# Three transfers per factor stack, short idle products around the first update, and chunk 0's x_high on VectorE

## The chip, the cores and the metric

The kernel runs on one core of a Trainium2 chip. The metric is the device time of one execution in microseconds (us), as a median over several runs. A profile is one further execution, and carries its own time and a span from the first to the last recorded instruction.

## The reference

For 32 batches, 512 rows and 512 features each, with rank-16 factors u (used on both sides) and one shared weight matrix W:

```python
z1 = jnp.einsum('bfi,bir->bfr', x, v[:, 0]) / inch      # v = u = fside, inch = 512
z = jnp.einsum('bfr,bor->bfo', z1, u[:, 0]) / r         # r = 16
y = jnp.einsum('bfi,oi->bfo', x, W) + fc_bias + z + b   # b = cond, per batch
return x + gelu(y, approximate=False)
```

All arrays are float32. Per batch this is one 512x512x512 product with the weight matrix W + u u^T / 8192, then a bias, an exact GELU and the residual.

## The kernel before

The program forms one weight matrix per batch. TensorE makes the rank-16 update u u^T into PSUM (`update`), VectorE scales it and adds W (`full_w`), and both the weights and x are split in two parts that TensorE multiplies at its float32r rate: a high part (`w_high`, `x_high`, a rounding copy on ScalarE) and a low part (`w_low`, `x_low`, the difference, on VectorE). A batch is then three products, high by high, high by low and low by high, summed in PSUM (`y`), 96 matmuls of 64 rows by 512 columns in four phases (`halves`, line 488; the matmul is line 485). ScalarE applies the GELU with the bias (line 309), VectorE adds x (line 414), and SyncE (SP) stores.

The batches go in 8 groups of 4 (`UNROLL`). The first and the last group are written out, the six in between are a hardware loop (`groups`, line 139). The order on each engine is the order in which its block is written; engines meet through counting semaphores. SP's queue is first in, first out: in the step of a batch it issues the stacks of the batch three ahead, then two stores, then a load of x.

The factors go through the same split. `f_parts` holds, for each group, 64 partitions (4 batches by 16 ranks) with three rows of 512 values: row 2 is the loaded value, row 0 its high part (`split_factors`, ScalarE, line 255), row 1 the low part (`low_factors`, VectorE, line 367). For the product u u^T of one batch, DMAs copy these rows into a stack, `f_stack` (`stack_factors`, line 181): four blocks of 16 partitions, each with a left side 0 and a right side 1, namely high-high, high-low, low-high and low-low. One matmul over the 64 stacked partitions gives the sum of the four (`rank_update`, line 561). Most stacks are copied twice, for the upper and the lower half of the partitions. A copy takes five DMAs, so a batch takes ten. The stack of batch 1 is one copy alone, and its last two DMAs are issued from ScalarE's queue (line 290).

The first batch has a path of its own. `WARM_UPS` idle products on zeros (line 585) run while the first transfers are under way. `first_update_edges` (line 549) makes the update for chunk 0 in two halves of 256 columns as soon as 16 rows of factors (`f_first`) have arrived. `full_edges` (line 358) turns each half into weights on VectorE, ScalarE makes x_high and the two halves of w_high (`high_pieces`, line 275), and TensorE goes through the four chunks of the first batch piece by piece (`piece`, line 512), with the updates for chunks 1 to 3 (`first_update`, line 556) and for batch 1 (`rank_update`) in between.

Of the kernel before, what the change touches and what calls it, by code (L numbers as in the profile page):

```python
# [26 lines left out]
P = 128  # L27
# [3 lines left out]
def cond_residual_kernel(nc, x_t, x_first, w_t, factors, cond, fc_bias, out_t):  # L31
# [13 lines left out]
    TILE = P // TILES  # L45
    PART_DMAS = 5
    ACT_PARTS = 3
    HALF = CHUNKS // 2
    PIECEWISE = 1
    WARM_UPS = 3  # L50
    EDGE = FEATURES // 2
# [7 lines left out]
    with ctx:  # L59
        def sb(name, shape, dt):  # L60
            return ctx.enter_context(nc.sbuf_tensor(name, shape, dt))
# [25 lines left out]

        idle = sb("idle", [P, ROWS], mybir.dt.bfloat16)
        idle_gelu = sb("idle_gelu", [P, 1], fp32)
# [13 lines left out]
        f_high_ready = sem("f_high_ready")  # L103
        f_low_ready = sem("f_low_ready")
        stack_zeroed = sem("stack_zeroed")
        stacked = [sem(f"stacked{s}") for s in range(SLOTS)]
# [73 lines left out]

        def stack_factors(engine, t, j, first=0, last=PART_DMAS):

            parts = f_parts[j * RANK:(j + 1) * RANK, bass.ds(t, 1), :, :].rearrange("r a h i -> r (a h) i")
            slot = j % SLOTS
            high, low = parts[:, 0:1, :], parts[:, 1:2, :]
            blocks = ((0, slice(0, 2), high.to_broadcast([RANK, 2, FEATURES])), (1, slice(0, 2), parts[:, 0:2, :]),
                      (2, slice(0, 1), low), (2, slice(1, 2), high),
                      (3, slice(0, 2), low.to_broadcast([RANK, 2, FEATURES])))
            for copy in range(1 if in_whole(t, j) else TILES):
                row = copy * TILE  # L190
                for g, sides, pair in blocks[first:last]:
                    engine.dma_start(f_stack[slot][row + g * RANK:row + (g + 1) * RANK, sides, :].bitcast(fp32),
                                     pair).then_inc(stacked[slot], 16)

# [3 lines left out]
        def _(sp):  # L198
# [11 lines left out]

            sp.wait_ge(f_low_ready, 1)
            stack_factors(sp, 0, 1, last=ACT_PARTS)
            load_x(sp, 0, 1)
# [4 lines left out]
            def step(t, j):  # L218
# [3 lines left out]
                if not (last_group and j >= UNROLL - 3):  # L222
                    t3, j3 = t + (j + 3) // UNROLL, (j + 3) % UNROLL

                    sp.wait_ge(update_ready, made(b + 1))
                    stack_factors(sp, t3, j3)
# [7 lines left out]
                for n, part in enumerate(parts):  # L234

                    sp.wait_ge(result_ready, 2 * b + n + 1)
                    store(sp, t, j, part)
                if j == 0 and not last_group:

                    sp.wait_ge(f_low_ready, t + 2)  # L240
                if not last_group:
# [9 lines left out]
        def _(act):  # L251
            def split_factors(t):

                act.wait_ge(f_loaded[t if isinstance(t, int) and t < 2 else 2], 16)
                nc.scalar.activation(f_parts[:, bass.ds(t, 1), 0, :].bitcast(fp32r),  # L255
                                     f_parts[:, bass.ds(t, 1), 2, :], ACT.Copy).then_inc(f_high_ready, 1)

            def split_x(t, j):
# [16 lines left out]
            def high_pieces(b, c):  # L275

                if b == 0:
                    act.wait_ge(x_first_loaded[c], 16)
                else:
                    act.wait_ge(x_loaded[b], 16)  # L280
                nc.scalar.activation(x_high[b][:, c, :], x_in[b][:, c, :], ACT.Copy).then_inc(x_high_ready, 1)  # L281
                rest = 0
# [5 lines left out]
                if b == 0 and c == 1:  # L288
                    act.wait_ge(f_low_ready, 1)
                    stack_factors(act, 0, 1, first=ACT_PARTS)  # L290
                act.wait_ge(full_w_ready, CHUNKS * b + c + 1)
# [28 lines left out]
            def step(t, j):  # L320
# [8 lines left out]
                if piecewise(tn, jn):  # L329
                    for c in range(CHUNKS // 2):  # L330
                        high_pieces(b + 1, c)
                elif not is_last(t, j):
                    split_x(tn, jn)
                    split_w(tn, jn)
                for m in range(CHUNKS if is_whole(t, j) else TILES):
                    gelu(t, j, m)
# [12 lines left out]
        def _(dve):  # L349
# [8 lines left out]
            def full_edges():  # L358

                dve.wait_ge(w_loaded[0], 16)  # L360
                dve.wait_ge(edge_update_ready, 1)
                full_weights(slice(0, 1), 0, EDGE, edge_full_w_ready)
                dve.wait_ge(update_ready, 1)
                nc.vector.scalar_tensor_tensor(full_w[:, 0, EDGE:FEATURES], y[CHUNKS - 1][:, EDGE:FEATURES], UPDATE_SCALE,
# [51 lines left out]
            def finish_previous(t, j):  # L416

                if not is_first(t, j):
                    add_x(*previous_batch(t, j), slice(HALF, CHUNKS))
                if j == 1 and not (isinstance(t, int) and t == GROUPS - 1):  # L420
                    low_factors(t + 1)

            def step(t, j):
# [12 lines left out]
                elif not is_last(t, j):  # L436


# [27 lines left out]
        def _(pe):  # L466
# [117 lines left out]
            for _ in range(WARM_UPS):  # L584
                nc.tensor.matmul(y[0][:, :], idle[:, 0:P], idle[:, :], start=True, stop=True)

            pe.wait_ge(f_first_zeroed, 2)
            pe.wait_ge(f_first_loaded, 16)
            first_update_edges()
            for c in range(CHUNKS):  # L590
                piece(0, c)
# [67 lines left out]
```

## Time and profile before

| | |
|---|---|
| median of 3 runs | 379.91 us (379.0, 379.91, 380.24) |
| the profiled execution | 379.44 us |
| its span | 377.6 us |
| TensorE busy in the span | 371.4 us (98%) |
| VectorE / ScalarE busy | 298.0 us (79%) / 203.9 us (54%) |
| DMA, mean over the span | 226 GB/s |

The span begins with the first recorded instruction and ends with the last, and 1.84 us of the execution's time lie around it. A row of the timeline gives start, duration, engine, source line, operation and tile, the shapes and the count of merged instructions, and in brackets the idle time before it with what ended it. Matmuls overlap at their ends, so a group of n matmuls lasts a little longer than n times their spacing. `SPq` and `ACTq` are DMA issues from SP's and ScalarE's queues; the transfers themselves run on.

### The profile page before, as it was taken

To read this page: it belongs to the slowest core of one execution; us is meant where nothing else is said; L and a number is where in the kernel's file an instruction comes from. 1 tells how busy PE (TensorE), PEld (TensorE's weight loads), DVE (VectorE), ACT (ScalarE), POOL (GpSimd) and SP (SyncE) were. 2 spreads that over 40 slices of the span, in tenths; PEclk is the share of its full clock that TensorE was granted. 3 is DMA by queue.
4 is the path that set the end of the run, shared out by engine and by line. 5 is a ranking of instruction groups with operands and counts; after the bars stand their busy time and mean duration, and the time that the engine had idled before them with its cause. 6 is when DMAs were issued, how large, how long until landed. Compare 5 with 4: busy or idle time off the path is not lost.

```text
span 377.6 us, 7909 instructions
## 1 busy us (share of the span) xinstructions
PE 371.4 (98%) x3113; PEld 303.2 (80%) x3113; DVE 298.0 (79%) x184; ACT 203.9 (54%) x210; POOL 0.7 (0%) x5
## 2 busy tenths in 40 slices
PE   7999999999999999999999999999999999999995
PEld 4778888888888888888888888888888888888874
DVE  5899778987778977788977878878778987778932
ACT  4585445565456565545566446575445665446532
POOL 0000000000000000000000000000000000000000
PEclk9999999999999999999999999999999999999999
DMA  7879999877787767787678877778877777873222
GB/s 250 204 190 330 305 273 259 286 224 231 222 265 236 209 229 229 229 258 242 196 228 237 244 245 234 206 230 230 246 243 231 211 227 231 245 243 125 113 113 111
DMA packets 27724, 85.50 MB, mean 226 GB/s; under 512 B 6784, under 2 KB 7168, under 8 KB 23744
## 3 DMA queue, kind: packets, MB, share of 16 engines
q1 hardware_dynamic: 27344, 84.83, 73.4%
q10 hardware_dynamic: 368, 0.49, 0.5%
q8 instruction: 9, 0.15, 0.2%
q14 instruction: 3, 0.02, 0.0%
HBM read 35.75 MB, written 33.55 MB: 184 GB/s over the span
## 4 chain that ended last, share of the span: by engine, by line
PE 97%; DMA 1%; ACT 0%; DVE 0%; SPq 0%; issue 0%
PE y L485 86%; PE update L578 4%; PE y L469 2%; PE y L473 2%; PE y L477 2%; PE update L558 1%; DMA x_in<-x_first 1%; DVE result L414 0%; ACT x_high L281 0%; ACT result L309 0%; SPq L202 0%; ACT w_high L285 0%
## 5 line engine op out<-in xcount | busy, mean ns | idle before, releaser
L485 PE MATMUL y<-x_low,w_high 64*128 64x512 f32 x960 | 186.9, 386 | 0.0
L485 PE MATMUL y<-x_high,w_high 64*128 64x512 f32 x960 | 186.9, 386 | 0.0
L309 ACT ACTIVATE result<-y,bias 128x512 f32<-128x512 f32 x129 | 81.4, 682 | 159.0 <-PE y L485 151.3
L485 PE MATMUL y<-x_high,w_low 64*128 64x512 f32 x960 | 128.3, 386 | 0.0
L414 DVE TENSOR_TENSOR result<-result,x_in 128x1024 f32<-128x1024 f32 (+1 forms) x66 | 78.4, 1189 | 55.4 <-ACT result L309 55.4
L485 PEld LDWEIGHTS y<-x_high,w_high 64*128 64x128 f32 x960 | 89.9, 184 | 18.9
L485 PEld LDWEIGHTS y<-x_low,w_high 64*128 64x128 f32 x960 | 89.9, 184 | 18.9
L485 PEld LDWEIGHTS y<-x_high,w_low 64*128 64x128 f32 x960 | 89.9, 184 | 18.9
L355 DVE SCALAR_TENSOR_TENSOR full_w<-update,base_w 128x2048 f32<-128x2048 f32 (+2 forms) x35 | 73.5, 2101 | 18.9 <-PE update L578 15.8
L351 DVE TENSOR_TENSOR w_low<-full_w,w_high 128x2048 fp32r<-128x2048 f32 (+1 forms) x35 | 73.6, 2101 | 0.3
L351 DVE TENSOR_TENSOR x_low<-x_in,x_high 128x2048 fp32r<-128x2048 f32 (+1 forms) x35 | 73.5, 2101 | 0.0
L272 ACT ACTIVATE w_high<-full_w 128x2048 fp32r<-128x2048 f32 x31 | 59.3, 1913 | 2.7 <-DVE full_w L355 2.7
L266 ACT ACTIVATE x_high<-x_in 128x2048 fp32r<-128x2048 f32 x31 | 59.4, 1916 | 0.3 <-DMA x_in<-x_t 0.3
L578 PE MATMUL update<-f_stack 64*128 64x512 f32 (+1 forms) x124 | 19.7, 388 | 0.0
L578 PEld LDWEIGHTS update<-f_stack 64*128 64x128 f32 (+1 forms) x124 | 11.9, 184 | 2.8 <-issue 0.4
L469 PE MATMUL y<-x_high,w_high 128*128 128x512 f32 x32 | 12.1, 428 | 0.3 <-ACT w_high L285 0.3
L473 PE MATMUL y<-x_low,w_high 128*128 128x512 f32 x32 | 12.4, 432 | 0.0
L477 PE MATMUL y<-x_high,w_low 128*128 128x512 f32 x32 | 9.5, 402 | 0.0
L469 PEld LDWEIGHTS y<-x_high,w_high 128*128 128x128 f32 x32 | 6.4, 203 | 2.6 <-ACT x_high L281 1.0
L473 PEld LDWEIGHTS y<-x_low,w_high 128*128 128x128 f32 x32 | 6.3, 197 | 2.6 <-issue 1.5
L477 PEld LDWEIGHTS y<-x_high,w_low 128*128 128x128 f32 x32 | 6.0, 188 | 1.7 <-issue 0.5
L351 DVE TENSOR_TENSOR f_parts<-f_parts (+1 forms) x8 | 5.4, 678 | 0.4 <-ACT f_parts L255 0.4
(24 smaller groups left out, 25.7 us busy)
## 6 DMA issues: line engine op xcount, KB each, us to landing
out_t<-result SPq DMA_DIRECT2D x63, 512.0 KB, 3.4
x_in<-x_t SPq DMA_DIRECT2D x31, 1024.0 KB, 6.4
f_stack<-f_parts SPq DMA_DIRECT2D x182, 64.0 KB, 4.1
f_stack<-f_parts SPq DMA_DIRECT2D x121, 32.0 KB, 4.2
x_in<-x_first SPq DMA_DIRECT2D x4, 256.0 KB, 3.9
base_w<-w_t SPq DMA_DIRECT2D x3, 256.0 KB, 4.9
f_parts<-factors SPq DMA_DIRECT2D x1, 768.0 KB, 6.8
base_w<-w_t ACTq DMA_DIRECT2D x1, 256.0 KB, 2.9
```

The costliest lines, as they stand in the source:

```text
L266: nc.scalar.activation(x_high[j % SLOTS][:, :, :], x_in[j][:, :, :], ACT.Copy).then_inc(x_high_ready, 1)
L272: nc.scalar.activation(w_high[j % SLOTS][:, :, :], full_w[:, :, :], ACT.Copy).then_inc(w_high_ready, 1)
L309: nc.scalar.activation(result[j % SLOTS][:, m, cols], y[m][:, cols], ACT.Gelu, bias=bias[:, bass.ds(b * CHUNKS + m, 1)]).then_inc(gelu_rea ...
L351: nc.vector.tensor_tensor(out, whole, high.bitcast(fp32), ALU.subtract).then_inc(ready, 1)
L355: nc.vector.scalar_tensor_tensor(full_w[:, chunks, start:stop], update[:, chunks, start:stop], UPDATE_SCALE, base_w[:, chunks, start:stop] ...
L414: nc.vector.tensor_tensor(part, part, x_in[j][:, chunks, cols], ALU.add).then_inc(result_ready, 1)
L469: nc.tensor.matmul(y[m][:, :], w_high[slot][:, c, m * P:(m + 1) * P], x_high[slot][:, c, :], start=(c == 0), stop=False)
L473: nc.tensor.matmul(y[m][:, :], w_high[slot][:, c, m * P:(m + 1) * P], x_low[slot][:, c, :], start=False, stop=False)
L477: mm = nc.tensor.matmul(y[m][:, :], w_low[slot][:, c, m * P:(m + 1) * P], x_high[slot][:, c, :], start=False, stop=(c == CHUNKS - 1))
L485: return nc.tensor.matmul(y[m][:, :], w[rows, c, m * P:(m + 1) * P], x[rows, c, :], start=first, stop=last)
L558: nc.tensor.matmul(update[:, c, :], f_first[:, c * P:(c + 1) * P], f_first[:, :], start=True, stop=True).then_inc(update_ready, 1)
L578: mm = nc.tensor.matmul(update[:, c, :], f_stack[slot][rows, 0, c * P:(c + 1) * P], f_stack[slot][rows, 1, :], start=True, stop=True)
```

## The change

1. `stack_factors` issues three DMAs per copy instead of five. The first writes high-high, the second low-low, each to 16 partitions; the third writes 32 partitions from one pattern that reads rows 0 and 1 and then rows 1 and 2 of `f_parts`. For that, row 2 has to hold the high part again: ScalarE writes it there (`repeat_factors`) once the low part exists, and SP waits for it (`f_again_ready`) where it stacks the first batch of a group. ScalarE issues no stack DMAs any more. `low_factors` moves ahead of the weights of the next batch on VectorE in the second step of a group.
2. The three idle products of 512 columns become sixteen of 128 columns; the zero tile is a quarter as wide. Three more idle products of 128 columns (`FILLERS`) follow the two edge updates.
3. Chunk 0's x_high of batch 0 is made by VectorE between the two halves of chunk 0's weights, no longer by ScalarE ahead of the first w_high.

```diff
-    PART_DMAS = 5
-    ACT_PARTS = 3
+    PART_DMAS = 3
-    WARM_UPS = 3
+    WARM_UPS = 16
+    FILLERS = 3
-        idle = sb("idle", [P, ROWS], mybir.dt.bfloat16)
+        idle = sb("idle", [P, P], mybir.dt.bfloat16)
...
-        def stack_factors(engine, t, j, first=0, last=PART_DMAS):
-            parts = f_parts[j * RANK:(j + 1) * RANK, bass.ds(t, 1), :, :].rearrange("r a h i -> r (a h) i")
+        def stack_factors(engine, t, j):
+            rows = f_parts[j * RANK:(j + 1) * RANK, bass.ds(t, 1), :, :].rearrange("r a h i -> r (a h) i")
             slot = j % SLOTS
-            high, low = parts[:, 0:1, :], parts[:, 1:2, :]
-            blocks = ((0, slice(0, 2), high.to_broadcast([RANK, 2, FEATURES])), (1, slice(0, 2), parts[:, 0:2, :]),
-                      (2, slice(0, 1), low), (2, slice(1, 2), high),
-                      (3, slice(0, 2), low.to_broadcast([RANK, 2, FEATURES])))
+            high, low = rows[:, 0:1, :], rows[:, 1:2, :]
+            shifted = bass.AP(tensor=rows.tensor, offset=rows.offset,
+                              ap=[list(rows.ap[0]), [FEATURES, 2], [1, 2 * FEATURES]])
             for copy in range(1 if in_whole(t, j) else TILES):
-                row = copy * TILE
-                for g, sides, pair in blocks[first:last]:
-                    engine.dma_start(f_stack[slot][row + g * RANK:row + (g + 1) * RANK, sides, :].bitcast(fp32),
-                                     pair).then_inc(stacked[slot], 16)
+                for first, count, pairs in ((0, RANK, high.to_broadcast([RANK, 2, FEATURES])),
+                                            (RANK, RANK, low.to_broadcast([RANK, 2, FEATURES])),
+                                            (2 * RANK, 2 * RANK, shifted)):
+                    row = copy * TILE + first
+                    engine.dma_start(f_stack[slot][row:row + count, :, :].bitcast(fp32),
+                                     pairs).then_inc(stacked[slot], 16)
...
-            sp.wait_ge(f_low_ready, 1)
-            stack_factors(sp, 0, 1, last=ACT_PARTS)
+            sp.wait_ge(f_again_ready, 1)
+            stack_factors(sp, 0, 1)
...
-                    sp.wait_ge(update_ready, made(b + 1))
+                    if j3 == 0:
+                        sp.wait_ge(f_again_ready, t + 2)
+                    else:
+                        sp.wait_ge(update_ready, made(b + 1))
                     stack_factors(sp, t3, j3)
...
-                if j == 0 and not last_group:
-                    sp.wait_ge(f_low_ready, t + 2)
...
+            def repeat_factors(t):
+                nc.scalar.activation(f_parts[:, bass.ds(t, 1), 2, :], f_parts[:, bass.ds(t, 1), 0, :],
+                                     ACT.Copy).then_inc(f_again_ready, 1)
...
-                if b == 0:
+                if c > 0:
                     act.wait_ge(x_first_loaded[c], 16)
-                else:
-                    act.wait_ge(x_loaded[b], 16)
-                nc.scalar.activation(x_high[b][:, c, :], x_in[b][:, c, :], ACT.Copy).then_inc(x_high_ready, 1)
+                    nc.scalar.activation(x_high[b][:, c, :], x_in[b][:, c, :], ACT.Copy).then_inc(x_high_ready, 1)
...
                     act.wait_ge(f_low_ready, 1)
-                    stack_factors(act, 0, 1, first=ACT_PARTS)
+                    repeat_factors(0)
...
+                if j == 1 and not last_group:
+                    repeat_factors(t + 1)
...
                 full_weights(slice(0, 1), 0, EDGE, edge_full_w_ready)
+                dve.wait_ge(x_first_loaded[0], 16)
+                nc.vector.tensor_copy(x_high[0][:, 0, :], x_in[0][:, 0, :]).then_inc(x_high_ready, 1)
                 dve.wait_ge(update_ready, 1)
...
-                if j == 1 and not (isinstance(t, int) and t == GROUPS - 1):
-                    low_factors(t + 1)
...
+                    if j == 1 and not (isinstance(t, int) and t == GROUPS - 1):
+                        low_factors(t + 1)
                     dve.wait_ge(update_ready, made(b + 1))
...
-                nc.tensor.matmul(y[0][:, :], idle[:, 0:P], idle[:, :], start=True, stop=True)
+                nc.tensor.matmul(y[0][:, 0:P], idle[:, :], idle[:, :], start=True, stop=True)
...
             first_update_edges()
+            for _ in range(FILLERS):
+                nc.tensor.matmul(y[0][:, 0:P], idle[:, :], idle[:, :], start=True, stop=True)
```

TensorE's queue at the start of the program, before the change; `idle` is the zero tile, `f_first` the first 16 rows of factors, and the names in brackets are the semaphores that a row waits for:

```order
L585 MATMUL y<-idle 128x512 [waits idle_zeroed]
L585 MATMUL y<-idle 128x512 x2
L551 MATMUL update<-f_first 128x256 [waits f_first_loaded,f_first_zeroed]
L553 MATMUL y<-f_first 128x256
L469 MATMUL y<-x_high,w_high 128x512 [waits edge_w_high_ready,x_high_ready]
```

The same place with the change:

```order
L595 MATMUL y<-idle 128x128 [waits idle_zeroed]
L595 MATMUL y<-idle 128x128 x15
L561 MATMUL update<-f_first 128x256 [waits f_first_loaded,f_first_zeroed]
L563 MATMUL y<-f_first 128x256
L601 MATMUL y<-idle 128x128 x3
L479 MATMUL y<-x_high,w_high 128x512 [waits edge_w_high_ready,x_high_ready]
```

Thirteen more idle products stand ahead of the edge updates and three new ones behind them; no wait is added.

VectorE's queue at the same place before, where rows L355 and L364 are the two halves of chunk 0's weights:

```order
L355 SCALAR_TENSOR_TENSOR full_w<-update,base_w 128x256 [waits edge_update_ready,w_loaded0]
L364 SCALAR_TENSOR_TENSOR full_w<-y,base_w 128x256 [waits update_ready]
L351 TENSOR_TENSOR x_low<-x_in,x_high 128x512 [waits x_high_ready]
L351 TENSOR_TENSOR f_parts<-f_parts 64x512 [waits f_high_ready]
L351 TENSOR_TENSOR w_low<-full_w,w_high 128x512 [waits w_high_ready]
```

And with the change:

```order
L364 SCALAR_TENSOR_TENSOR full_w<-update,base_w 128x256 [waits edge_update_ready,w_loaded0]
L373 CAST x_high<-x_in 128x512 [waits x_first_loaded0]
L375 SCALAR_TENSOR_TENSOR full_w<-y,base_w 128x256 [waits update_ready]
L360 TENSOR_TENSOR x_low<-x_in,x_high 128x512 [waits x_high_ready]
L360 TENSOR_TENSOR f_parts<-f_parts 64x512 [waits f_high_ready]
L360 TENSOR_TENSOR w_low<-full_w,w_high 128x512 [waits w_high_ready]
```

The CAST is chunk 0's x_high; it stands between the halves, with a wait of its own for x.

ScalarE's queue before, from the first x_high to the weights of chunk 1:

```order
L281 ACTIVATE x_high<-x_in 128x512 [waits x_first_loaded0]
L285 ACTIVATE w_high<-full_w 128x256 [waits edge_full_w_ready]
L292 ACTIVATE w_high<-full_w 128x256 [waits full_w_ready]
L255 ACTIVATE f_parts<-f_parts 64x512 [waits f_loaded_group0]
L281 ACTIVATE x_high<-x_in 128x512 [waits x_first_loaded1]
L192 DMA f_stack<-f_parts 16x512 [waits f_low_ready]
L192 DMA f_stack<-f_parts 16x2x512
L292 ACTIVATE w_high<-full_w 128x512 [waits full_w_ready]
```

And with the change:

```order
L291 ACTIVATE w_high<-full_w 128x256 [waits edge_full_w_ready]
L298 ACTIVATE w_high<-full_w 128x256 [waits full_w_ready]
L258 ACTIVATE f_parts<-f_parts 64x512 [waits f_loaded_group0]
L287 ACTIVATE x_high<-x_in 128x512 [waits x_first_loaded1]
L263 ACTIVATE f_parts<-f_parts 64x512 [waits f_low_ready]
L298 ACTIVATE w_high<-full_w 128x512 [waits full_w_ready]
```

The first x_high has gone, and where two DMAs were issued the high part of the factors is written a second time (L263); SP's three DMAs for batch 1 wait for that row.

## Rows read from the trace of the kernel before

**Rows 1.** The page: busy time of each engine, and the chain by line.

```profile
PE 371.4 (98%) x3113; PEld 303.2 (80%) x3113; DVE 298.0 (79%) x184; ACT 203.9 (54%) x210; POOL 0.7 (0%) x5
...
PE y L485 86%; PE update L578 4%; PE y L469 2%; PE y L473 2%; PE y L477 2%; PE update L558 1%; DMA x_in<-x_first 1%; DVE result L414 0%; ACT x_high L281 0%; ACT result L309 0%; SPq L202 0%; ACT w_high L285 0%
```

**Rows 2.** TensorE's costliest group: count | busy us, mean ns | idle us before it.

```profile
L485 PE MATMUL y<-x_low,w_high 64*128 64x512 f32 x960 | 186.9, 386 | 0.0
```

**Rows 3.** The chain in order of time: start us, us, what; the head.

```profile
7.49 1.71 PE update L558 x2
9.20 1.02 PE y L473 x4
...
22.61 10.92 PE y L485 x96
```

**Rows 4.** Timeline of TensorE, before the first batch's products.

```profile
1.32 1.46 PE L585 MATMUL y<-idle 128*128 128x512 bf16 x3 [1.32 <-POOL idle L463]
3.11 1.19 PE L551 MATMUL update<-f_first 128*128 128x256 f32 x2 [0.33 <-DMA f_first<-factors]
4.10 1.06 PE L553 MATMUL y<-f_first 128*128 128x256 f32 x2
5.44 2.05 PE L469 MATMUL y<-x_high,w_high 128*128 128x512 f32 x4 [0.28 <-ACT w_high L285]
```

**Rows 5.** One stretch: length; busy PE, PEld, DVE, ACT, POOL; PEclk, DMA, GB/s.

```profile
6.00:6.50 0.50, 0.50 (x3) 0.35 (x2) 0.22 (x1) 0.50 (x3) 0.00 (x0) 1.00 1.11 381
```

**Rows 6.** Timeline of GpSimd, ScalarE and VectorE up to the second weight half.

```profile
0.74 0.53 POOL L463 MEMSET idle<- 128x512 bf16 x1 [0.29 <-POOLq L651]
...
4.31 0.63 ACT L281 ACTIVATE x_high<-x_in 128x512 fp32r<-128x512 f32 x1 [1.61 <-DMA x_in<-x_first]
4.43 0.42 DVE L355 SCALAR_TENSOR_TENSOR full_w<-update,base_w 128x256 f32<-128x256 f32 x1 [1.31 <-PE update L551]
...
4.88 0.42 ACT L285 ACTIVATE w_high<-full_w 128x256 fp32r<-128x256 f32 x1
...
5.20 0.42 DVE L364 SCALAR_TENSOR_TENSOR full_w<-y,base_w 128x256 f32<-128x256 f32 x1 [0.35 <-PE y L553]
...
5.66 0.42 ACT L292 ACTIVATE w_high<-full_w 128x256 fp32r<-128x256 f32 x1 [0.35 <-DVE full_w L364]
```

**Rows 7.** Timeline of VectorE: a one-operand and a two-operand instruction over 512 values.

```profile
0.91 0.48 DVE L399 MEMSET f_first<- 64x512 f32 x1 [0.91 <-PEq L651]
...
6.62 0.69 DVE L351 TENSOR_TENSOR f_parts<-f_parts 64x512 fp32r<-64x512 f32 x1 [0.40 <-ACT f_parts L255]
```

**Rows 8.** Timeline: factors and stacks of batch 1, and what uses them.

```profile
5.98 0.61 ACT L255 ACTIVATE f_parts<-f_parts 64x512 fp32r<-64x512 f32 x1
...
7.34 2.27 SPq L192 DMA_DIRECT2D f_stack<-f_parts  x3
...
9.65 0.65 SPq L173 DMA_DIRECT2D x_in<-x_t  x1
...
15.45 1.07 PE L578 MATMUL update<-f_stack 128*128 128x512 f32 x4
15.46 1.92 ACT L266 ACTIVATE x_high<-x_in 128x2048 fp32r<-128x2048 f32 x1 [0.29 <-DMA x_in<-x_t]
...
16.55 2.29 DVE L355 SCALAR_TENSOR_TENSOR full_w<-update,base_w 128x2048 f32<-128x2048 f32 x1 [0.45 <-PE update L578]
```

**Rows 9.** The tile f_stack, issue to landing: first 25 us, then the whole span.

```profile
DMA to landing us min/median/max: 2.1/3.4/5.3
...
DMA to landing us min/median/max: 2.0/4.1/11.9
```

**Rows 10.** Timeline of VectorE and ScalarE in a group's second step, then the chain.

```profile
74.17 2.28 DVE L351 TENSOR_TENSOR w_low<-full_w,w_high 128x2048 fp32r<-128x2048 f32 x1
...
76.31 1.27 ACT L309 ACTIVATE result<-y,bias 128x512 f32<-128x512 f32 x2 [3.74 <-PE y L485]
...
79.32 10.88 PE y L485 x96
```

More of the change, by code:

```diff
@@ L104, in cond_residual_kernel @@
         f_low_ready = sem("f_low_ready")
+        f_again_ready = sem("f_again_ready")
         stack_zeroed = sem("stack_zeroed")
```

## Prediction

> **What bounds the kernel now.** I read the page first. TensorE is busy for 371.4 of 377.6 us, and the chain that ended last lies on one line of it, 485, for 86% [rows 1]. The groups by line then show that the 960 products of one kind on that line waited 0.0 us altogether [rows 2]. From 22.61 us on, the chain has 96 products in 10.9 us, then the update of the next batch, and so on to the end [rows 3]. So after 22.61 us only TensorE's own work counts, and the change leaves that as it is. What it can move is the head, some 17 us of products after the start of the first batch at 5.44 us [rows 4].
>
> In the head the reader should look at how long equal work takes. Four products of 512 columns take 2.05 us from 5.44 [rows 4], and four of the same size 1.02 us from 9.20 [rows 3]. That is the lower of TensorE's two levels (1.2 GHz) up to about 9.2 us, and the upper (2.4 GHz) from there. The granted clock in the slow part reads 1.00 [rows 5], so I take the level from the durations. What did the engine do before it rose? Idle products from 1.32 to 2.78, a gap of 0.33 until the factors land, the edge updates from 3.11 to 5.16, a gap of 0.28, and then work without a gap from 5.44 [rows 4]: 9.20 - 5.44 = 3.76 us of it.
>
> **The idle products.** Their number of columns goes from 3 x 512 = 1536 to 16 x 128 = 2048. The zero tile takes 0.53 us to clear [rows 6]; a quarter of its width I estimate at 0.2, so TensorE starts near 1.0 instead of 1.32. An idle product of 512 columns lasts (1.46 - 0.2)/3 = 0.42 us, where 0.2 is the tail of the last one (an estimate), so one of 128 columns costs 0.107 if weights load beside the previous product, as they do now. Sixteen take 1.7 us and end at 2.7, with the tail 2.9; the gap before 3.11 falls from 0.33 to about 0.2. The three fillers add 0.32 us behind 5.16 and end at 5.48 with their tail, so the second gap closes. Neither is on the path: the edge updates wait for the factors, and the first product for w_high.
>
> What do closed gaps give? At most, nothing breaks the activity from 1.0 on and the clock is up by 5.44. At least, nothing changes. I take the middle, which is nearest to the rows: a continuous stretch now begins at 3.11 instead of 5.44, since only the second gap vanishes, and the clock rises as long after it as before: 9.20 - 2.33 = 6.87. Then 2.33 us of slow work take half as long (1.02 against 2.05): **a gain of 1.16 us**. The upper end is 3.76 / 2 = 1.9, less a wait: the third product needs the second half of w_high, which is ready at 5.66 + 0.42 = 6.08 [rows 6], and with fast products TensorE would want it near 5.9, so some 0.3 us go back: 1.6. The lower end is 0.
>
> **x_high on VectorE.** Today ScalarE makes it from 4.31 to 4.94 and starts the first w_high at 4.88, but the weights' first half is ready only at 4.43 + 0.42 = 4.85 [rows 6], so ScalarE is not late, and freeing it gains nothing. VectorE has 0.35 us of idle time between the halves, waiting for TensorE until 5.20 [rows 6]. No row shows this copy. It is bounded below by a one-operand instruction over 512 values, 0.48, and above by a two-operand one, 0.69 [rows 7]. Started at about 4.8 it ends at 5.27 to 5.48. TensorE's first product waits for w_high, ready at 5.30, and starts 0.14 later, at 5.44; with x_high at 5.48 it would start 0.18 later. The second weight half slips by 0.07 to 0.28, and with it the low parts, which TensorE reads only from 9.20 [rows 3]. I take 0.48, as the copy too has one tensor to read, and so a cost of 0; the range keeps 0.2.
>
> The Trainium skill (VectorE: DVE Perf Modes, "The perf-mode tier table") says that an fp32 copy within SBUF runs at two elements a cycle and a two-tensor operation at one; by its figures my estimate for the copy is 0.42 us, which would give a cost of 0 as well, against 0.2 by the two-operand row. No run here shows it yet.
>
> **The stacks.** SP loses four of ten DMA issues per batch and ScalarE its two; the bytes stay. For batch 1 there is a new link: ScalarE writes the high part again after the low part is done at 6.62 + 0.69 = 7.31 [rows 7], for 0.61 as the same copy takes now [rows 8], until 7.96. SP issues three DMAs from 8.0 at 2.27/3 = 0.76 each, the last at 9.5, and it lands 3.4 us (median) to 5.3 us (longest) later [rows 9]: at 12.9 to 14.8. TensorE needs it at 15.45 [rows 8], or at 14.3 after the gain. By the median there is no wait. The load of x for batch 1, behind them on SP, goes out at 10.3 instead of 9.65. ScalarE's x_high would start at 16.1 instead of 15.46 and end at 18.0, before VectorE is done with the weights at 16.55 + 2.29 = 18.84 [rows 8]; after a gain of 1.1 that slack is just used up. Cost 0.
>
> In each later group ScalarE does one more copy of 0.6 us, where it sits idle for 3.74 [rows 10], and VectorE splits the factors ahead of the weights instead of behind; the weights may slip by some tenths, but all the low parts stay done at 74.17 + 2.28 = 76.45, 2.9 us before TensorE turns to that batch at 79.32 [rows 10]. SP stacks a group's first batch after the new copy, about two batches before its use. Cost 0; without these covers each would cost its own length per group, 6 x 0.6 = 3.6 us over the span at worst.
>
> **The sum.** 379.44 - 1.16 + 0 + 0 = 378.3 us for an execution like the profiled one. That lies 0.47 below the median of 379.91, and the three runs spread over 1.24 us. As the head's slow stretch is the one part whose length can move like that, I set the sum against the median: 379.91 - 1.16 = **378.7 us**.
>
> **Rivals.** A measurement of this kernel can tell about 0.3% (1.1 us) from no change.
>
> *The clock rises before the first batch.* For it: the gaps shrink from 0.6 to about 0.2 us in all. Against: 0.33 and 0.28 sufficed to keep the clock down for 6 us after 1.32. It gives 379.91 - 1.6 = 378.3.
>
> *The fillers do nothing for the clock* (the change does not do what it is built for): zeros may not be the activity that counts, or the gap at 3.11 is what matters. The three idle products of today are zeros too and brought no rise by 5.44. It gives 379.9, or 380.1 with a slow copy.
>
> The Trainium skill (TensorE: Matmul & The Clock Gate, "What's actually happening") says that the low clock is the default, that activity releases it, and that the moment is not tied to the kernel's start, so that one kernel has more or fewer slow products from run to run. By it the 9.2 us of one execution is one draw, and the gain differs between runs. The spread of 1.24 us before would agree with that.
>
> *Slower: the stack of batch 1 lands late.* Its place is the update between chunks 1 and 2 of the first batch. Today five DMAs on two queues start at 7.34; now three start at 8.0, the last with 128 KB. It decides once that one needs over 5.9 us (9.5 + 5.9 = 15.4). Against it: the longest in the head took 5.3. For it: the longest anywhere took 11.9 [rows 9]. At 8 us it costs 9.5 + 8 - 15.45 = 2.0, with no gain from the clock: 382.0.
>
> **How the numbers follow.** Chances: the forecast 0.50, an early rise 0.20, no effect 0.22, the late stack 0.08. The forecast is good to about half a microsecond for the draw of the clock, and 378.77 is the bound of "faster", so half of it counts as faster: with the early rise, 0.45. Same: the other half and nearly all of no effect, 0.46. Slower: the late stack and a little, 0.09. The range runs from 377.8 (an early rise with half a microsecond of luck) to 380.1 (no effect and a slow copy); it leaves out the late stack.
>
> **What would show it.** Right: groups of four head products near 1.0 us from about 7 us on, the chain's first 96 products starting at about 21.4 instead of 22.61, no idle time of TensorE ahead of the second stack update, and 10.9 us per batch after that. Wrong: slow products until 9 us again, or idle time ahead of the update for batch 1, or the first product after 5.5.

## The result and the profile after

The changed kernel takes 378.42 us (median of 14 runs, 378.1 to 379.27), the kernel before 379.96 us in the same set (14 runs, 379.0 to 382.3). The ratio is 0.9956, with a 95% interval from 0.9937 to 0.9974: faster by 1.0 to 2.4 us. The forecast was 378.7. The profiled execution of the change took 378.88 us, 0.56 less than that of before, with a span of 377.1 us.

TensorE's groups by line in the change (count | busy us, mean ns | idle us before it) answer to [rows 2]:

```profile
L495 PE MATMUL y<-x_high,w_high 64*128 64x512 f32 x960 | 190.2, 386 | 1.4 <-ACT result L315 1.4
L495 PE MATMUL y<-x_low,w_high 64*128 64x512 f32 x960 | 190.1, 386 | 0.0
```

TensorE waits 1.4 us where it waited 0.0. TensorE's timeline in the head answers to [rows 4]:

```profile
1.00 1.89 PE L595 MATMUL y<-idle 128*128 128x128 bf16 x16 [1.00 <-POOL idle L473]
2.76 1.19 PE L561 MATMUL update<-f_first 128*128 128x256 f32 x2
...
5.10 1.45 PE L479 MATMUL y<-x_high,w_high 128*128 128x512 f32 x4
6.38 1.02 PE L568 MATMUL update<-f_first 128*128 128x512 f32 x2
...
22.18 0.50 PE L495 MATMUL y<-x_high,w_high 64*128 64x512 f32 x2 [1.43 <-ACT result L315]
```

Before the change, the same timeline goes on behind [rows 4] like this:

```profile
7.29 1.91 PE L558 MATMUL update<-f_first 128*128 128x512 f32 x2
8.21 2.01 PE L473 MATMUL y<-x_low,w_high 128*128 128x512 f32 x4
...
21.88 0.73 PE L578 MATMUL update<-f_stack 64*128 64x512 f32 x4
```

The idle products run until the factors are there, the first four products take 1.45 us instead of 2.05, and the update pair behind them is at the upper clock level (1.02 against 1.91 us). The clock was up even sooner, as the first product by itself shows, in the change and then before:

```profile
5.10 0.47 PE L479 MATMUL y<-x_high,w_high 128*128 128x512 f32 x1
```

```profile
5.44 0.77 PE L469 MATMUL y<-x_high,w_high 128*128 128x512 f32 x1 [0.28 <-ACT w_high L285]
```

So the clock rose near 5 us, not at 6.87 as forecast. That the four products take 1.45 us and not 1.02 is mostly the wait of the third for the second half of w_high, done at 5.34 + 0.42 = 5.76:

```profile
5.34 0.42 ACT L298 ACTIVATE w_high<-full_w 128x256 fp32r<-128x256 f32 x1 [0.39 <-DVE full_w L375]
```

TensorE reaches the second stack update at 20.02 instead of 21.88, but then stands still for 1.43 us. The chain in order of time shows for what (start us, us, what):

```profile
2.33 4.36 DMA x_in<-x_first
...
6.71 0.63 ACT x_high L287
7.34 0.53 ACT f_parts L263
...
9.97 7.17 DMA x_in<-x_t
...
18.99 1.16 ACT w_high L280
...
20.79 1.25 ACT result L315 x2
...
22.18 11.18 PE y L495 x95
...
33.80 10.88 PE y L495 x96
...
372.21 0.92 PE y L487 x4
```

And its end before the change, with the second batch after the first:

```profile
33.99 10.88 PE y L485 x96
...
372.42 0.92 PE y L477 x4
```

The chain of the change goes back over two GELUs of batch 0, ScalarE's copies of batch 1, x of batch 1 (landing at 17.14), SP's three stack DMAs and the new copy of the factors to the load of x's second chunk. Batch 1 starts at 22.18, where the prediction's own sign of being right was about 21.4. Batch 2 starts at 33.80, before the change at 33.99: of 1.86 us won in the head, 0.2 is left in this execution. From there on each batch takes the same 10.88 us and update.

The rest of the 0.5 us by which the span is shorter lies behind TensorE's last product: it ends 4.3 us before the end of the span in the kernel before, 4.0 in the change. The same 0.3 us separate all profiles below: 4.3 in the three with five DMAs per copy (before, e1, e3), 4.0 in the eleven with three. So this part comes from the new stacks. The last GELU, addition and stores take the same times in both kernels; why the program ends sooner behind them is not shown.

VectorE's timeline shows the moved copy, which answers to the bounds of [rows 7]:

```profile
4.08 0.43 DVE L364 SCALAR_TENSOR_TENSOR full_w<-update,base_w 128x256 f32<-128x256 f32 x1 [0.96 <-PE update L561]
...
4.55 0.43 DVE L373 CAST x_high<-x_in 128x512 fp32r<-128x512 f32 x1
...
4.89 0.42 DVE L375 SCALAR_TENSOR_TENSOR full_w<-y,base_w 128x256 f32<-128x256 f32 x1
```

It takes 0.43 us, below both bounds, and the second weight half starts behind it without a wait.

### The profile page after: what moved, and what is told of

The parts are those of the page before. It is cut to its first block, busy times and chain, and to the rows that moved or that the text cites. A ratio compares the mean times of both kernels' runs of the same rounds, so it can differ in the third digit from the quotient of the medians.

```text
span 377.1 us, 7821 instructions
## 1 busy us (share of the span) xinstructions
PE 370.7 (98%) x3129; PEld 313.8 (83%) x3129; DVE 297.8 (79%) x185; ACT 207.6 (55%) x217; POOL 0.4 (0%) x5
## 4 chain that ended last, share of the span: by engine, by line
PE 93%; DMA 3%; ACT 1%; SPq 1%; issue 1%; DVE 0%
PE y L495 87%; PE update L588 3%; DMA x_in<-x_t 2%; DMA x_in<-x_first 1%; PE y L479 1%; PE y L487 1%; PE y L483 1%; SPq L194 1%; ACT result L315 0%; ACT w_high L280 0%; DVE result L425 0%; ACT x_high L287 0%; SPq L206 0%; ACT f_parts L263 0%; SPq L204 0%
## 5 line engine op out<-in xcount | busy, mean ns | idle before, releaser
L495 PE MATMUL y<-x_high,w_high 64*128 64x512 f32 x960 | 190.2, 386 | 1.4 <-ACT result L315 1.4
L495 PE MATMUL y<-x_low,w_high 64*128 64x512 f32 x960 | 190.1, 386 | 0.0
L495 PEld LDWEIGHTS y<-x_high,w_high 64*128 64x128 f32 x960 | 93.2, 184 | 17.5 <-issue 1.8
L495 PEld LDWEIGHTS y<-x_low,w_high 64*128 64x128 f32 x960 | 93.2, 184 | 15.6
L495 PEld LDWEIGHTS y<-x_high,w_low 64*128 64x128 f32 x960 | 93.1, 184 | 15.7
L364 DVE SCALAR_TENSOR_TENSOR full_w<-update,base_w 128x2048 f32<-128x2048 f32 (+2 forms) x35 | 73.4, 2097 | 14.2 <-PE update L588 12.9
```

Source lines behind the costliest of these rows:

```text
L364: nc.vector.scalar_tensor_tensor(full_w[:, chunks, start:stop], update[:, chunks, start:stop], UPDATE_SCALE, base_w[:, chunks, start:stop] ...
L495: return nc.tensor.matmul(y[m][:, :], w[rows, c, m * P:(m + 1) * P], x[rows, c, :], start=first, stop=last)
```

## The experiments

All were timed in rounds against the kernel before, in sets that share a chip; the time given is the median of a version's runs in its set, and the ratio is to the kernel before. The kernel before had medians of 379.96, 380.06, 379.76 and 379.80 us in the four sets.

### First set: each part alone, and the load moved

**e1**, the idle products alone:

```diff
-    WARM_UPS = 3
+    WARM_UPS = 16
+    FILLERS = 3
```

(with the narrow zero tile and the loop of fillers, on the kernel before)

> The kernel before with the idle products of the change alone (sixteen of 128 columns, three fillers, the narrow zero tile); stacks and x_high stay as before. Theory A (the idle products bring the gain, and the new stacks give part of it back through a late load of x for batch 1): TensorE's products reach the 0.23 us spacing before 6 us, the load of x for batch 1 lands near 15.5 us as before, TensorE idles under 0.6 us between 20 and 23 us, and the time is 1.4 to 1.9 us under the kernel before, so no worse than the whole change. Rival B (the gain comes from fewer stack transfers or from x_high on VectorE): no gain beyond 0.4 us. Rival C (the moment at which the clock rises is chance and the profiled execution was a lucky one): slow products until 8 us or later.

Measured: 381.54 us (378.87 to 383.82), ratio 1.0017 [0.9984, 1.0051], so neither a gain nor a loss is shown. Theory A misses the time and rival B meets it, though for another reason: the clock is up early, as A says and C does not (four products in 1.49 us, the pair in 1.02), and x of batch 1 lands in time (at 15.2 us), but further on, in the profiled execution of 382.44 us, TensorE waits for a stack. The chain, then TensorE, then stretches by engine (columns as in [rows 5]):

```profile
35.38 10.55 DMA f_stack<-f_parts
...
46.70 12.54 PE y L486 x96
...
59.70 10.88 PE y L486 x96
```

```profile
45.98 0.73 PE L579 MATMUL update<-f_stack 64*128 64x512 f32 x4 [2.61 <-DMA f_stack<-f_parts]
```

```profile
24.00:28.00 4.00, 4.00 (x38) 3.31 (x36) 4.00 (x4) 3.72 (x2) 0.00 (x0) 1.00 0.44 70
...
36.00:40.00 4.00, 4.00 (x38) 3.32 (x36) 2.45 (x2) 3.32 (x2) 0.00 (x0) 1.00 1.01 372
...
48.00:52.00 4.00, 4.00 (x27) 3.18 (x26) 4.00 (x3) 1.91 (x1) 0.00 (x0) 0.69 0.87 248
```

SP issues ten stack DMAs one by one from 18.8 to 26.3 us, while the DMA engines go down to 0.44 busy; the loads and stores queued behind them then come in a lump (1.01 busy), and the last stack DMA of that lump takes 10.55 us to land. TensorE loses 2.61 us, and then 1.66 more, as the granted clock falls to 0.69 for a stretch and the batch takes 12.54 us instead of 10.88. The same stretch of time in the kernel before, and then in the change:

```profile
24.00:28.00 4.00, 4.00 (x39) 3.28 (x38) 4.00 (x4) 2.80 (x2) 0.00 (x0) 1.00 0.44 61
```

```profile
24.00:28.00 4.00, 4.00 (x40) 3.39 (x38) 4.00 (x4) 2.35 (x2) 0.00 (x0) 1.00 0.92 205
```

So the quiet stretch belongs to the five-DMA stacks, with or without the new idle products. In the profile of the kernel before it costs TensorE nothing, as TensorE comes to each batch 1.5 us later; in e1 it does.

**e2**, the stacks alone: the change with the old idle products and x_high on ScalarE.

> The change with the old idle products (three of 512 columns, no fillers) and x_high of chunk 0 on ScalarE, so that only the three-transfer stacks and what they need are new. Theory A: the clock rises near 9 us as before, the load of x for batch 1 lands after 16.5 us (15.4 before), and as TensorE itself is late by then most of that is covered: within 0.5 us of the kernel before, rather slower. Rival B: faster by 1 us or more. Rival D (the late load in the profiled execution of the change was chance, not the new stacks): the load lands near 15.5 us.

Measured: 379.37 us (378.46 to 379.91), ratio 0.9976 [0.9959, 0.9993]: a small gain, where theory A wanted none. ScalarE's x_high of batch 1 starts at 16.71 (before: 15.46), so the late load belongs to the new stacks, against rival D. All profiles agree: the load takes 5.3 to 5.8 us from issue to landing in the three with five DMAs per copy (before, e1, e3), and 6.2 to 7.4 in the eleven with three. No run of this version is above 380 us. Its profiled execution happens to have the clock up by about 7.5 us (the first four products in 2.04 us, the pair in 1.20).

**e3**, x_high of chunk 0 on VectorE alone:

```diff
+                dve.wait_ge(x_first_loaded[0], 16)
+                nc.vector.tensor_copy(x_high[0][:, 0, :], x_in[0][:, 0, :]).then_inc(x_high_ready, 1)
```

> The kernel before with chunk 0's x_high on VectorE alone. Theory A: the copy takes 0.43 us, TensorE's first product starts at 5.1 to 5.5 us, the clock still rises near 9 us, and the time is within 0.4 us of the kernel before; a gain of up to 0.5 us if x often lands after the first weight half. Rival B: faster by 1 us or more.

Measured: 379.91 us, ratio 0.9997 [0.9971, 1.0022]. The first product starts at 5.52, the first four take 2.05 us, the pair 1.91: theory A, and no gain.

**e4**, the load of x for batch 1 ahead of the stack:

```diff
+            load_x(sp, 0, 1)
             sp.wait_ge(f_again_ready, 1)
             stack_factors(sp, 0, 1)
-            load_x(sp, 0, 1)
```

> The whole change, with SP issuing the load of x for batch 1 ahead of the stack of batch 1 (and of the wait for the factors) instead of behind it. Theory A: the load lands before 14 us instead of 17.1, ScalarE and VectorE are done with batch 1's parts in time, TensorE's 1.4 us of idle time before batch 1 go, and the time is 0.7 to 1.4 us under that of the whole change, near 377.3 us. Rival E (the stack of batch 1, now behind a transfer of 1 MB, lands late instead): idle time of TensorE ahead of the update for batch 1 at 13.6 us, and no gain or a loss. Rival F (TensorE waits at that place for the GELU of batch 0 alone, whatever x does): the idle time stays at 1 us or more.

Measured: 379.48 us (378.81 to 383.54), ratio 0.9978 [0.9943, 1.0014]. Theory A's time is missed. x lands at 13.5 us and the idle time before batch 1 is gone, so rival F falls; but now the stack is late, as rival E has it, at the place that the prediction's late-stack rival had named. TensorE's timeline:

```profile
15.08 1.17 PE L588 MATMUL update<-f_stack 128*128 128x512 f32 x4 [0.60 <-issue]
```

### Second set: which idle products, and the change again

**e5** is the change, unedited, for a second profile.

> The changed kernel once more, unedited, for a second profiled execution beside the others of this set. Theory A2 (the clock rises before 7 us and part of the gain is lost waiting for x of batch 1, which the transfers land at a moment that varies): 378.1 to 379.3 us, the clock up before 7 us again, the load of x for batch 1 landing between 15.5 and 17.5 us and TensorE idle ahead of batch 1 for as long as it lands after about 15.8 us. No execution above 380 us.

Measured: 378.48 us (377.86 to 379.04), ratio 0.9966 [0.9954, 0.9978]. The clock is up as early; x lands at 16.11 instead of 17.14, and TensorE's wait falls to 0.2 us:

```profile
9.92 6.19 DMA x_in<-x_t
...
21.15 11.19 PE y L495 x96
```

**e6**, the change with x_high of chunk 0 back on ScalarE.

> The change with chunk 0's x_high back on ScalarE, ahead of the first w_high. Theory A2 (x_high matters only if x lands after the first weight half): within 0.3 us of the whole change, or up to 0.6 us slower where the first load of x lands near 4.5 us; TensorE's first product at 5.1 to 5.7 us. Rival G (the two copies in parallel are worth more): slower by 0.8 us or more than the whole change.

Measured: 379.02 us, ratio 0.9974 [0.9962, 0.9985]. Within what theory A2 allows; the interval overlaps that of e5, so a small worth of the copy's place is neither shown nor excluded. This version is e2 with the new idle products, and e2 had a ratio of 0.9976: here, too, the idle products by themselves show no gain.

**e7**, the change without fillers (`FILLERS = 0`).

> The change without the three fillers behind the edge updates, with the sixteen short idle products. Theory of the prediction (closing the second gap makes the stretch count from 3.1 us on): the clock rises near 9 us again and the time goes up by 0.7 to 1.2 us over the whole change. Rival H (the longer idle stretch ahead of the edge updates does it, the fillers nothing): within 0.3 us of the whole change, the clock up before 7 us.

Measured: 378.87 us, ratio 0.9971 [0.9957, 0.9984], and the clock is up early all the same:

```profile
5.06 1.60 PE L479 MATMUL y<-x_high,w_high 128*128 128x512 f32 x4 [0.29 <-DVE x_high L373]
6.50 1.02 PE L568 MATMUL update<-f_first 128*128 128x512 f32 x2
```

Rival H: the fillers are not what raised it. The gap of 0.29 us that they were to close is there, and the clock rises in the first four products all the same. The time lies 0.39 us above e5, with overlapping intervals.

**e8**, the change with the three long idle products (`WARM_UPS = 3`, the wide tile) and the fillers.

> The change with three idle products of 512 columns and the wide zero tile as before, but with the three fillers. Theory of the prediction: as the second gap stays closed, the clock still rises near 7 us, and the time is within 0.4 us of the whole change. Rival H: the clock rises near 9 us, and the time goes up by 0.7 to 1.2 us.

Measured: 378.72 us, ratio 0.9958 [0.9940, 0.9975], no slower than the change, though its first four products are slow:

```profile
5.25 2.05 PE L479 MATMUL y<-x_high,w_high 128*128 128x512 f32 x4
7.09 1.17 PE L568 MATMUL update<-f_first 128*128 128x512 f32 x2
```

The clock behaved nearly as the theory said (up by about 7.5 us), and the time is within the 0.4 us that it allowed. But the time is no worse than with the clock up near 5, so no dependence of the change's time on the rise is shown. The chain tells why: in each of these versions, and in e10 below, batch 1 starts a fixed time after x of batch 1 has landed.

| version | x of batch 1 lands | batch 1 starts | between |
|---|---|---|---|
| change | 17.14 | 22.18 | 5.04 |
| e5 | 16.11 | 21.15 | 5.04 |
| e6 | 17.27 | 22.30 | 5.03 |
| e7 | 17.78 | 22.80 | 5.02 |
| e8 | 17.40 | 22.44 | 5.04 |
| e10 | 17.47 | 22.51 | 5.04 |

The landings are the chain's start and duration added, as 9.97 + 7.17 = 17.14. The 5.04 us are x_high (1.9), w_high (1.9) and two GELUs (1.25) in a row on ScalarE.

### Third and fourth set: that chain cut, then the idle products undone

**e9**, x_high of batch 1 on VectorE as well:

```diff
-                    split_x(tn, jn)
+                    if not is_first(t, j):
+                        if is_first(tp, jp):
+                            act.wait_ge(x_high_ready, made(1))
+                        split_x(tn, jn)
                     split_w(tn, jn)
...
+                if is_first(t, j):
+                    dve.wait_ge(x_loaded[1], 16)
+                    nc.vector.tensor_copy(x_high[1][:, :, :], x_in[1][:, :, :]).then_inc(x_high_ready, 1)
```

> The change, with the whole x_high of batch 1 (128 partitions by 2048) made by VectorE as well, behind batch 1's weights, instead of by ScalarE. Theory J (with the clock up early, TensorE starts batch 1 a fixed 5.04 us after x of batch 1 has landed, which is x_high, w_high and two GELUs in a row on ScalarE): ScalarE does w_high before x lands, batch 1 starts at most 3.9 us after the landing (the copy at about 1.2 us, x_low at 2.3), so 0.5 to 1.4 us earlier than in the change, and the time is 377.2 to 378.1 us. Rival K (TensorE's own products bind the start of batch 1, and the 5.04 us are chance): no difference from the change.

Measured: 378.22 us (377.76 to 379.83), ratio 0.9964 [0.9948, 0.9980]: just outside theory J's range, and no difference from the change is shown. The profiled execution had x's first chunk late, TensorE idle ahead of it, and the clock down until about 9.6 us despite the new idle products:

```profile
5.70 2.07 PE L485 MATMUL y<-x_high,w_high 128*128 128x512 f32 x4 [0.63 <-DVE x_high L376]
7.58 1.91 PE L574 MATMUL update<-f_first 128*128 128x512 f32 x2
```

**e10**, the high part of the factors written again ahead of x_high of chunk 1:

```diff
+                if c == 1:
+                    act.wait_ge(f_low_ready, 1)
+                    repeat_factors(0)
                 if c > 0:
...
-                if b == 0 and c == 1:
-                    act.wait_ge(f_low_ready, 1)
-                    repeat_factors(0)
```

> The change, with ScalarE writing the high part of the factors again ahead of x_high of chunk 1 instead of behind it, so that the stack of batch 1 no longer waits for the load of x's chunk 1. Theory J: SP starts the stack up to 1 us earlier where chunk 1 lands at 7.4 us or later, and 0.2 us earlier where it lands at 6.6; x of batch 1 lands as much earlier, and the time falls by 0.1 to 0.6 us under the change. Rival K: no difference.

Measured: 378.57 us, ratio 0.9968 [0.9949, 0.9987]: no difference from the change is shown, against theory J for this edit. In its profile the factors landed at 6.25, and the stack started no earlier.

**e11**, both edits.

> Both edits at once. Theory J: the start of batch 1 is no longer set by x but by TensorE's own products, at 20.5 to 21 us, and the time is 377.0 to 377.8 us. Rival L (another wait takes the place, for example the low weights of batch 1 in its first phase): within 0.3 us of the change.

Measured: 378.06 us (377.67 to 379.28), ratio 0.9953 [0.9938, 0.9967]. Batch 1 starts at 21.15, 3.67 us after x has landed at 10.54 + 6.94 = 17.48:

```profile
10.54 6.94 DMA x_in<-x_t
...
17.50 1.24 DVE x_high L460
...
18.76 2.29 DVE x_low L363
21.05 2.21 DVE w_low L363
...
23.31 9.40 PE y L501 x80
```

Theory J gave 20.5 to 21 us for the start and 377.0 to 377.8 for the time, and both are missed by a little. The chain now runs over VectorE's low parts of batch 1, as rival L names. The median is the lowest of all versions, but its interval overlaps that of the change: a gain over it is not shown.

**e12**, e11 with the idle products of the kernel before.

> The best version so far (both edits of the last run on top of the change) with the idle products of the kernel before: three of 512 columns, no fillers, the wide zero tile. With x of batch 1 no longer the last wait, the clock's rise should show in the time. Theory of the prediction (idle products bring the clock up earlier, and each microsecond of it is worth half a microsecond): the clock rises between 7 and 9.5 us instead of near 5.5, batch 1 starts at 21.6 to 22.6 us instead of 21.15, and the time is 0.6 to 1.4 us above the version with the new idle products, so 378.7 to 379.5 us. Rival M (the idle products are worth nothing, the stacks are the whole gain): within 0.3 us of it, 377.8 to 378.4 us.

Measured: 379.18 us (377.89 to 380.57), ratio 0.9987 [0.9969, 1.0005]: 1.1 us above e11, with intervals that just do not overlap. Rival M falls. The profiled execution is its fastest, in which the factors landed early enough to leave no gap behind the old idle products:

```profile
2.74 1.19 PE L566 MATMUL update<-f_first 128*128 128x256 f32 x2
...
5.08 1.68 PE L484 MATMUL y<-x_high,w_high 128*128 128x512 f32 x4 [0.29 <-ACT w_high L293]
6.60 1.02 PE L573 MATMUL update<-f_first 128*128 128x512 f32 x2
```

The rise over all profiles, from the first four products (wait for w_high included) and the update pair behind them (slow: 2.05 and 1.91 us):

| idle products | profiles | first four, us | the pair, us |
|---|---|---|---|
| old, no fillers | before, e3, e2, e12 | 2.05, 2.05, 2.04, 1.68 | 1.91, 1.91, 1.20, 1.02 |
| old, with fillers | e8 | 2.05 | 1.17 |
| new, no fillers | e7 | 1.60 | 1.02 |
| new, with fillers | change, e1, e4, e5, e6, e9, e10, e11 | 1.45, 1.49, 1.91, 1.41, 1.53, 2.07, 1.31, 1.42 | seven times 1.02, e9 1.91 |

## Why the time came out near the forecast

*What bounds the kernel.* Right: from batch 2 on, all profiles without a stall show 10.88 us and an update per batch. Beside the head, only the 0.3 us behind TensorE's last product moved.

*The idle products.* That they bring the clock up earlier was right; the step by which they do it failed. In the prediction the fillers closed the second gap, and so the clock rose at 6.87. But e7 has no fillers and the second gap of 0.29 us, and its clock is up as early as in e1 and e6, which have them. In the profiles the sixteen short products do most of it: with them the pair is fast in eight of nine profiles, the one without fillers among them; with the old ones in one of five, and nearly so in two more (e2, e8). They start 0.3 us earlier and run up to the landing of the factors, or end 0.15 to 0.22 us before it (e1, e4, e6, e10, e11), as the prediction said. The rise near 5 us in the change is that of the rival "the clock rises before the first batch", priced at 1.6 us with the wait for w_high in it. TensorE reached the second stack update 1.86 us earlier, of which 0.34 are an earlier first product (5.10 against 5.44) and 1.5 the clock's. How much comes from the number of products, how much from their length and how much from the earlier start was not tried.

*What the earlier rise is worth.* In the prediction, each microsecond of slow work saved came off the time. In the change as it stands no run shows this: adding the new idle products to the kernel before (e1), adding them to the stacks (e6 against e2) and putting the three long ones back into the change (e8 against e5) leave the time where it was within the intervals. Only when x_high of batch 1 is off ScalarE's queue do they pay, 1.1 us (e12 against e11), close to the 1.16 forecast.

*One row read wrongly.* The prediction took "1.02 us from 9.20" in the chain [rows 3] for four whole products. In the timeline these four begin at 8.21 and last 2.01 us; the chain counts only what is left of them once the pair before has ended. That the clock rose near 9.2 stands: the fast pair behind them takes 1.02 us from 10.06, and four fast products take 1.08 from 11.84.

*The moment of the rise.* With the old idle products five profiles have it anywhere from about 6.3 to 9.4 us, and the earlier the factors land the earlier it is: the edge updates start at 2.74 (e12), 2.92 (e8), 3.08 (e2), 3.11 (before) and 3.19 us (e3). With the new ones it lies between about 5 and 7 us, but near 9.6 in e9, where TensorE stood idle for 0.63 us ahead of the first product. The times of e12 spread over 2.7 us, those of e11 over 1.6. The Trainium skill (TensorE: Matmul & The Clock Gate, "What's actually happening") lets the moment of the rise move from run to run, and the runs agree.

*x_high on VectorE.* Right with a cost of 0 and a gain of 0: e3 shows no change of the time, and e6 leaves at most some tenths open. The copy took 0.43 us. The Trainium skill (VectorE: DVE Perf Modes, "The perf-mode tier table") gave the prediction its estimate of 0.42; the 2048 values of e9 and e11 took 1.22 to 1.24 us, as that table has it, too. The trace agrees.

*The stacks, first term.* Right: no wait ahead of the update for batch 1. The late stack of the slower rival came only where x was put ahead of it (e4, 0.6 us).

*The stacks, second term: the load of x for batch 1.* This step failed. The prediction let the load go out 0.6 us later and land at 16.1, and compared ScalarE's x_high only with VectorE's weights. The load went out 0.3 us later but took 7.17 us, and behind x_high ScalarE's queue holds w_high and the two GELUs that TensorE's first phase of batch 1 waits for, 5.04 us in all. It cost 1.43 us in one profile and 0.2 in the other. That the new stacks lengthen the load is shown (6.2 to 7.4 us in eleven profiles, 5.3 to 5.8 in the three with the old ones); whether it is the DMA of 32 partitions or the stacks of the next batches, issued faster now, was not separated.

*The stacks, third term: fewer DMAs are worth nothing.* This step failed as well. Alone they give 0.2% [0.07%, 0.4%] (e2), about 0.6 us, of which the 0.3 us behind TensorE's last product stand in every profile with the new stacks. And without them the early clock was lost to a late stack further on in the profile of e1. The sum had no term for SP's saved issue time, and in the profile of before nothing waited for it; with TensorE 1.5 us ahead something did. That the kernel before has such stalls in some executions fits its spread (to 382.3 in the set of the result, where the change ends at 379.27), but no such run was profiled.

So the forecast gain of 1.16 us met a measured one of 1.0 to 2.4 by another sum: an earlier rise of the clock than forecast, given back in large part to x of batch 1, and a gain from the stacks that the sum had at zero. That the errors came near to cancelling is luck. Some 0.6 us are shown to be the stacks'; how the rest of the 1.5 us between the medians divides is open.

## What to carry to other kernels

A stage that is made faster meets the next queue: before pricing a head gain, follow each transfer and each in-order queue that the head feeds, with everything that stands behind the awaited item, not only the first user. Time that a DMA queue spends on issuing is not free because nothing waits for it in one profile: in the kernel before, ten issues per batch leave the DMA engines at 0.44 busy for a while and then a lump of transfers behind, which costs nothing until TensorE runs earlier (e1). And a part that shows nothing alone (the idle products: e1, and e6 against e2) can be worth its full price once the wait behind it is gone (e11 against e12); test parts on top of the change as well as on the kernel before.

## What was not expected of the hardware

While stack DMAs run, the DMA engines are as busy as with large loads but move little more than a third of the bytes. Two stretches of the change (columns as in [rows 5]):

```profile
11.00:12.00 1.00, 1.00 (x5) 0.47 (x4) 0.67 (x2) 0.38 (x1) 0.00 (x0) 1.00 0.95 152
...
13.00:14.00 1.00, 1.00 (x6) 0.82 (x5) 0.90 (x3) 0.27 (x1) 0.00 (x0) 1.00 0.99 401
```

The kernel before shows the same in these stretches (0.88 busy at 160 GB/s, 0.99 at 410). So a load among stack DMAs can take longer though its bytes are the same. And a stall of TensorE can cost more than its length: after 2.61 us of idle time (e1) the next batch took 12.54 us instead of 10.88, and after 1.9 us (e7) batch 1 took 12.77 against 11.18 in the change, with a granted clock of 0.50 from 24 to 26 us; after 1.43 (the change) and 1.6 (e10) it did not.
